# Six heads instead of four through VectorE's subtraction, in two graphs of every four

## The chip, the cores and the metric

The kernel runs on one core of a Trainium2 chip. The metric is the device time of one execution in microseconds (us). Engines are named as the profile names them: PE is TensorE (PEld its weight loads), DVE is VectorE, ACT is ScalarE, POOL is GpSimd, SP the engine that issues most DMAs.

## The reference

`x` holds 128 graphs of 128 nodes with 128 features. The output is attention inside each graph, then a mixture of experts per node, both with a residual. Only the attention matters here:

```
xn     = layernorm(x)
q,k,v  = xn @ Wq + bq, xn @ Wk + bk, xn @ Wv + bv        # 8 heads of 16
scores = einsum('bhqd,bhkd->bhqk', q, k) / sqrt(16)
scores = where(adj > 0, scores, -9e15)                    # per graph, 128 x 128 per head
attn   = softmax(scores, axis=-1)
out    = einsum('bhqk,bhkd->bhqd', attn, v)
x      = x + out @ Wo + bo
```

After it come a router (top 2 of 8 experts), a shared expert, the routed experts and a combination of their outputs.

## The kernel before, in words

The attention phase (`attention_phase`) handles the 128 graphs in 32 groups of four. Every engine runs its own written-out program, `step(g, q)`, for each group `g`; `pair_blocks` calls it for groups 0 to 3 written out, for groups 4 to 29 in a loop of two groups per turn (26 groups), and for the last two written out. Inside a step, `j` = 0 to 3 are the four graphs, called here the first to the fourth. The order on each engine is the order in the code; engines meet at semaphores only.

For each graph `t` the path of the softmax is:

- PE makes the scores of all eight heads in four PSUM banks, `S`: L815 (product of keys and queries, negated) and L818 (adds the mask). It first waits for `sub_done` and `direct_done` of the graph before (L811, L812), since `S` has one buffer. In the first graph of a group it also waits for the group's mask, `mask_ready` (L810).
- DVE takes the minimum of each head's negated scores (L524, in `softmax_shift`), and then subtracts: for the heads 0 to `SHIFTED`-1 it writes minimum minus score to `probs` (L527, one instruction), which ends with `sub_done`.
- ACT meanwhile takes the other heads straight from `S`, one exponential per head with the minimum as its bias (L684), which ends with `direct_done`. Later, after copying transposed probabilities (L690), it takes the exponential of the subtracted heads in one instruction (L694).
- In the next graphs PE transposes the probabilities (L827, L864 into `PT`, copied to `pT` by ACT in L679 and L690), multiplies them with the values (L853 into `OD`, copied to `oT` by L697), and turns the result (L836 into `ON`).

Between these stand the other tasks of the group. They share one PSUM bank `M0`: in the first graph the router's logits (L785), in the second the output projection of two groups ago (`out`, L767 and L771), in the third the queries and keys of the next group (`Q`, `K`, L737), in the fourth its values (`V`, L743), which have to wait until ACT has emptied the keys out of the bank (L649, two instructions).

DVE's other work follows the subtraction of each graph. First graph: the attention's normalisation (L511, L515), then the layernorm statistics of group g+2 (L388, L396). Second: the residual (L477, waits for `out`), then `choose`, six small instructions (L538 to L551). Third: normalisation, second statistics (L491, L499). Fourth: `place` (L557, L559, L563), the mask of the next group (L505), and `low_output` (L483, waits for ACT's L639). PE's product with the values (L853) in the fourth graph waits for L557 through `slot_terms` (L850), because both use the bank `OD`.

Of the kernel before, what the change touches and what calls it, by code (L numbers as in the profile page):

```python
# [5 lines left out]
ALU = mybir.AluOpType  # L6
# [8 lines left out]
P = 128  # L15
# [3 lines left out]
H = 8  # L19
# [1 line left out]
VW = 2 * HD  # L21
HH = H // 2
NEG = -9000000000000000.0
SHIFTED = 4
EPS = 1e-5
E = 8
EA = E + 1
# [24 lines left out]
def attention_phase(nc, ctx, d, x_res, x_rows, row_words, logits, rt, row_sent, xT_dram, slots_dram):  # L52
# [36 lines left out]
    probs = sb("probs", [P, 2, H, P])  # L89
# [20 lines left out]
    smin = sb("smin", [P, H])  # L110
# [26 lines left out]
    s = {n: sem(n) for n in names}  # L137
# [243 lines left out]
    def _(dve):  # L381
# [135 lines left out]
                              rden[:, :, :].rearrange("p j h -> p (j h)").unsqueeze(2).to_broadcast([P, 2 * H, HD]),  # L517
                              ALU.mult).then_inc(s["norm_done"], 1)

        def softmax_shift(t, b):  # L520

            wait(dve, "s_ps", t + 1)
            wait(dve, "sub_done", t)
            dve.tensor_reduce(smin[:].rearrange("p (r e) -> p r e", e=2), S_heads, AX_X, ALU.min).then_inc(s["min_done"], 1)  # L524
            wait(dve, "min_done", t + 1)
            wait(dve, "pt_ps", 2 * (t - 1))
            dve.tensor_tensor(probs[:, b, 0:SHIFTED].rearrange("p (r e) k -> p r e k", e=2),  # L527
                              smin[:, 0:SHIFTED].rearrange("p (r e) -> p r e", e=2).unsqueeze(3).to_broadcast([P, SHIFTED // 2, 2, P]),
                              S_heads[:, 0:SHIFTED // 2], ALU.subtract).then_inc(s["sub_done"], 1)

        def choose(g, q):

# [32 lines left out]
        def step(g, q):  # L565
            if isinstance(g, int) and g == -1:
                stats1(0, 0)
                gather1(0, 0)
                norm_first()
                projection_weights()  # L570
                stats1(1, 1)
                gather1(1, 1)
                mask(0, 0)
                router_weights()
                rank_tables()
                bias_pieces()
                return
            for j in range(GT):
                t = g * GT + j
                if has(t, 0, NT):  # L580
                    softmax_shift(t, j % 2)
                if j == 1 and has(g, 2):
                    residual(g - 2)
                if j == 3 and has(g, 4):
                    place(g - 4, q)
                if j % 2 == 0 and has(g, 1):
                    normalise((g - 1) * 2 + j // 2, g - 1, 1 - q, j)
                if j == 2 and has(g, 2):
                    stats2(g - 2)
                    gather2(g - 2)  # L590
                if j == 3 and has(g, -1):
                    mask(g + 1, 1 - q)
                if j == 3 and has(g, 1):
                    low_output(g - 1)
                if j == 1 and has(g, 4):
                    choose(g - 4, q)
                if j == 0 and has(g, -2):
                    stats1(g + 2, q)
                    gather1(g + 2, q)
# [22 lines left out]
    @nc_block.scalar  # L622
    def _(act):
        for dst, src in ((wq, d["Wq"]), (wk, d["Wk"]), (wv, d["Wv"]), (parity[:], d["parity"]),
                         (cols[:, 0:1], d["bq"].unsqueeze(1)), (cols[:, 1:2], d["bk"].unsqueeze(1))):
            act.dma_start(dst, src).then_inc(consts_proj, 16)
        act.wait_ge(consts_proj, 16 * N_PROJ)
        act.activation(parity_s[:], parity[:], ACT.Copy, scale=1.0 / (XS * WS)).then_inc(parity_scaled, 1)

        def high_half(g):  # L630
            wait(act, "xn_ready", g + 1)
            wait(act, "xnT_in", g * 16)
            act.activation(xn16[:, :, 0], xn[:], ACT.Copy).then_inc(s["xhi_done"], 1)

        def high_output(g):

            wait(act, "norm_done", (g + 1) * GT // 2)
            wait(act, "aT_in", g * 16)
            act.activation(at16[:, :, 0], attn[:, :, :, :].rearrange("p j h c -> p j (h c)"), ACT.Copy)\  # L639
                .then_inc(s["ahi_done"], 1)  # L640

        def evac(task, g, q):
            if task == "Q":
                wait(act, "q_ps", g + 1)
                act.activation(QT[:, q], M0[:, :], ACT.Identity, bias=qb[:], scale=-0.25 / (XS * WS)).then_inc(s["q_sb"], 1)
            elif task == "K":
                wait(act, "k_ps", g + 1)
                for e in range(2):
                    last = act.activation(KT[:, q, e], M0[:, :], ACT.Identity, bias=kb[:, e:e + 1], scale=parity_s[:, e:e + 1])  # L649
                last.then_inc(s["k_sb"], 1)  # L650
            elif task == "V":
                wait(act, "v_ps", g + 1)
                act.activation(V[:, q, :, :, 0:HD].rearrange("p j h c -> p (j h) c"),
                               M0[:, :].rearrange("p (j c) -> p j c", c=HD), ACT.Copy,
                               scale=1.0 / WS).then_inc(s["v_sb"], 1)
            elif task == "lg":
                set_up(act, g)
                wait(act, "lg_ps", g + 1)
                act.activation(logits[:, bass.ds(g * GT, GT), :], M0[:, 0:GT * E].rearrange("p (j e) -> p j e", e=E),
                               ACT.Copy, scale=1.0 / (XS * WS)).then_inc(s["lg_sb"], 1)  # L660

        def keep_transposed(t, half):
            wait(act, "pt_ps", 2 * t + half + 1)
            if half == 0:
                wait(act, "pv_ps", t - 1)
            return PT[:, :, :]

        def step(g, q):
            for j in range(GT):
                t = g * GT + j  # L670
                b = {0: ("V", g, q), 1: ("lg", g - 4, q), 2: ("Q", g + 1, 1 - q), 3: ("K", g + 1, 1 - q)}[j]
                if isinstance(g, int) and g == -1 and j == 0:
                    high_half(0)
                    act.wait_ge(bias_cols, 2)
                    act.wait_ge(parity_scaled, 1)
                if b and has(b[1]):
                    evac(*b)
                if has(t, 1, NT):
                    act.activation(pT[:, (j - 1) % 2, 0:HH], keep_transposed(t - 1, 0), ACT.Copy).then_inc(s["pt_sb"], 1)  # L679
                if has(t, 0, NT):  # L680
                    wait(act, "min_done", t + 1)
                    wait(act, "pt_ps", 2 * (t - 1))
                    for h in range(SHIFTED, H):
                        last = act.activation(probs[:, j % 2, h], S_heads[:, h // 2, h % 2], ACT.Exp,  # L684
                                              bias=smin[:, h:h + 1], scale=-1.0)
                    last.then_inc(s["direct_done"], 1)
                if j == 3 and has(g, 1):
                    high_output(g - 1)
                if has(t, 1, NT):
                    act.activation(pT[:, (j - 1) % 2, HH:H], keep_transposed(t - 1, 1), ACT.Copy).then_inc(s["pt_sb"], 1)  # L690
                if has(t, 0, NT):
                    wait(act, "sub_done", t + 1)
                    pr = probs[:, j % 2, 0:SHIFTED]
                    act.activation(pr, pr, ACT.Exp).then_inc(s["exp_done"], 1)  # L694
                if has(t, 2, NT):
                    wait(act, "pv_ps", t - 1)
                    act.activation(oT[:], OD[:, 0:2 * P].rearrange("p (a t) -> p a t", a=2), ACT.Copy).then_inc(s["o_sb"], 1)  # L697
                if j == 1 and has(g, -2) and not (isinstance(g, int) and g < 0):
                    high_half(g + 2)
                if isinstance(g, int) and g == -1 and j == 3:  # L700
                    high_half(1)

        def drain():
            evac("lg", NG - 4, 0)
            act.activation(pT[:, 1, 0:HH], keep_transposed(NT - 1, 0), ACT.Copy).then_inc(s["pt_sb"], 1)
            act.activation(pT[:, 1, HH:H], keep_transposed(NT - 1, 1), ACT.Copy).then_inc(s["pt_sb"], 1)
            for t in (NT - 2, NT - 1):
                wait(act, "pv_ps", t + 1)
                act.activation(oT[:], OD[:, 0:2 * P].rearrange("p (a t) -> p a t", a=2), ACT.Copy).then_inc(s["o_sb"], 1)
            act.wait_ge(last_aT_ps, 1)  # L710
            wait(act, "out_ps", NG - 1)
            act.activation(aT16[:, :, 0], last_aT, ACT.Copy).then_inc(s["ahi_done"], 1)
            for g in range(NG - 3, NG):
                evac("lg", g, g % 2)

        pair_blocks(act, step)
        drain()

# [940 lines left out]
```

## Time and profile before

| | |
|---|---|
| median of 3 runs | 1289.5 us (1286.26 to 1293.18) |
| the profiled execution: its own time, its span | 1284.22 us, 1282.2 us |
| PE busy | 1061.0 us, 83% of the span |
| DVE busy | 1007.3 us, 79% |
| ACT busy | 900.2 us, 70% |
| POOL busy | 862.9 us, 67% |

The attention phase is roughly the first 560 us of the span; the routed and shared experts fill the rest. A profile row of the timeline gives the start and the duration of an instruction (or of several of one kind that follow each other), its engine, line, and operands; in brackets stands how long the engine was idle just before it, and which instruction's end released it. "issue" in brackets means that the engine waited for nothing that the profile shows.

### The profile page before, as it was taken

The page shows a single profiled execution, that of the slowest core. Times are in us where ns is not written, and L with a number is a line of the kernel's source. Part 1 is how long each engine was busy: PE and PEld are TensorE (multiplying, and loading weights), DVE is VectorE, ACT ScalarE, POOL GpSimd, SP SyncE. Part 2 cuts the span into 40 slices and gives each one's busy share as a digit, 9 for nine tenths or more (in the row PEclk, how much of TensorE's full clock was granted, in tenths as well). Part 3 has the DMA queues.
Part 4 walks back from the last instruction along what each step waited for, and adds up shares of the span by engine and source line. Part 5 has one row for each costly group of instructions (what it writes and reads, how often), then busy time and mean ns, then how long its engine had stood idle before and what let it go on. Part 6 is the DMA issues. An engine that isn't in the chain of part 4 may idle for free. (4 is left out here: it accounts for less than half of the span.)

```text
span 1282.2 us, 40036 instructions
## 1 busy us (share of the span) xinstructions
PE 1061.0 (83%) x12584; PEld 765.9 (60%) x12585; DVE 1007.3 (79%) x2443; ACT 900.2 (70%) x1962; POOL 862.9 (67%) x894
## 2 busy tenths in 40 slices
PE   4899999999999999962789998899999999889100
PEld 2666666666666666641466776577777777778100
DVE  6688888888888888864577887677877777667498
ACT  3999999999999999950667886666666666567000
POOL 4267888888888888757667776277777777766200
PEclk9999999999999999995889999899999999999655
DMA  3355444444444443333346552544444444333398
GB/s 89 59 98 108 102 98 107 115 107 114 112 111 112 102 97 98 83 71 99 95 114 172 150 145 69 86 98 100 101 99 94 99 99 98 75 68 73 135 357 302
DMA packets 306212, 144.64 MB, mean 113 GB/s; under 512 B 224807, under 2 KB 284365, under 8 KB 306139
## 3 DMA queue, kind: packets, MB, share of 16 engines
q1 hardware_dynamic: 271738, 101.31, 34.7%
q0 software_dynamic: 16896, 33.86, 8.1%
q10 hardware_dynamic: 17504, 8.59, 2.3%
q8 instruction: 34, 0.56, 0.2%
q14 instruction: 40, 0.32, 0.1%
HBM read 47.95 MB, written 54.04 MB: 80 GB/s over the span
## 5 line engine op out<-in xcount | busy, mean ns | idle before, releaser
L1463 POOL DMA_INDIRECT pairs_dram<-x_rows x272 | 279.1, 1026 | 124.1 <-issue 80.9
L1141 ACT ACTIVATE hid<-Z,biases 128x512 f32<-128x512 f32 (+1 forms) x336 | 207.9, 631 | 139.7 <-PE Z L1109 101.4
L1156 DVE SCALAR_TENSOR_TENSOR h<-hid,h 128x512 f16<-128x512 f32 (+1 forms) x288 | 183.7, 650 | 54.4 <-ACT h L1132 49.5
L1121 PEld LDWEIGHTS Y<-w,h 128*128 128x128 f16 x3168 | 185.5, 99 | 27.5 <-issue 9.9
L1121 PE MATMUL Y<-w,h 128*128 (+1 forms) x3168 | 192.6, 220 | 11.0 <-DVE h L1156 9.5
L524 DVE TENSOR_REDUCE smin<-S 128x8 f32<-128x1024 f32 x128 | 156.6, 1223 | 25.5 <-PE S L818 25.2
L1254 POOL DMA_INDIRECT slots_dram<-x_rows,pair_slot x128 | 131.8, 1030 | 47.7 <-issue 24.2
L684 ACT ACTIVATE probs<-S,smin 128x128 f32<-128x128 f32 x512 | 147.9, 387 | 21.2 <-DVE smin L524 18.1
L1109 PE MATMUL Z<-x_rows,w 128*128 128x512 f16 (+1 forms) x720 | 150.1, 355 | 10.4 <-DMA x_rows<-slots_dram 5.9
L352 POOL DMA_INDIRECT slots_dram<-x_rows,pair_slot x116 | 118.5, 1022 | 31.6 <-issue 23.0
L1132 ACT ACTIVATE h<-hid 128x512 f16<-128x512 f32 (+1 forms) x176 | 105.8, 601 | 20.8 <-ACT hid L1141 5.5
L815 PE MATMUL S<-KT,QT 32*128 32x256 f32 x1024 | 92.4, 428 | 28.8 <-ACT probs L684 23.5
L1121 PE MATMUL Y<-w,x_rows 128*128 x1632 | 102.6, 221 | 7.9 <-DVE x_rows L1516 7.4
L1121 PEld LDWEIGHTS Y<-w,x_rows 128*128 128x128 f16 x1632 | 97.2, 99 | 17.8 <-issue 9.9
L1156 DVE SCALAR_TENSOR_TENSOR x_rows<-hid,x_rows 128x512 f16<-128x512 f32 (+1 forms) x160 | 97.1, 619 | 13.0 <-ACT x_rows L1132 10.0
L1109 PEld LDWEIGHTS Z<-x_rows,w 128*128 x720 | 66.5, 100 | 65.2 <-issue 16.1
L527 DVE TENSOR_TENSOR probs<-smin,S 128x512 f32<-128x512 f32 x128 | 88.1, 688 | 14.4
L1516 DVE SCALAR_TENSOR_TENSOR x_rows<-Y,logits 128x512 f32<-128x512 f32 (+1 forms) x80 | 48.9, 612 | 63.0 <-DMA pairs_dram<-x_rows 52.0
L679 ACT ACTIVATE pT<-PT 128x512 f32<-128x512 f32 x127 | 77.2, 608 | 24.2 <-PE PT L827 20.7
L690 ACT ACTIVATE pT<-PT 128x512 f32<-128x512 f32 x127 | 79.9, 629 | 7.9 <-PE PT L864 7.9
L694 ACT ACTIVATE probs<-probs 128x512 f32<-128x512 f32 x128 | 85.2, 666 | 0.0
L864 PE MATMUL PT<-ident,probs 128*128 128x128 f32 x508 | 80.3, 280 | 2.4 <-ACT pT L679 1.3
(222 smaller groups left out, 2163.4 us busy)
## 6 DMA issues: line engine op xcount, KB each, us to landing
y_pairs<-pairs_dram SPq DMA_DIRECT2D x32, 512.0 KB, 6.0
x_res<-in_x_dram SPq DMA_DIRECT2D x32, 256.0 KB, 3.4
adj<-in_adj_dram SPq DMA_DIRECT2D x32, 256.0 KB, 3.2
xT_dram<-xT SPq DMA_DIRECT2D x32, 256.0 KB, 3.7
xTu<-xT_dram SPq DMA_DIRECT2D x32, 256.0 KB, 3.4
out_dram<-x_res ACTq DMA_DIRECT2D x16, 512.0 KB, 10.7
pairs_dram<-x_rows POOLq DMA_INDIRECT x272
slots_dram<-x_rows,pair_slot POOLq DMA_INDIRECT x256, 2.3
```

The lines of the kernel that those rows point to most:

```text
L352: pool.indirect_dma_start(slots_dram, bass.IndirectOffsetOnAxis(ap=rt.pair_slot[:, g * GT + j, 0:1], axis=0), row_words[:, g * GT + j, :], ...
L524: dve.tensor_reduce(smin[:].rearrange("p (r e) -> p r e", e=2), S_heads, AX_X, ALU.min).then_inc(s["min_done"], 1)
L527: dve.tensor_tensor(probs[:, b, 0:SHIFTED].rearrange("p (r e) k -> p r e k", e=2), smin[:, 0:SHIFTED].rearrange("p (r e) -> p r e", e=2).u ...
L684: last = act.activation(probs[:, j % 2, h], S_heads[:, h // 2, h % 2], ACT.Exp, bias=smin[:, h:h + 1], scale=-1.0)
L815: pe.matmul(S_heads[:, r], QT[rows, q, j * P:(j + 1) * P], KT[rows, q, :, j * P:(j + 1) * P], start=True, stop=False)
L1109: mm = pe.matmul(self.bank(b, c)[:, 0:w], self.w1[:, k, :, c * P:(c + 1) * P][:, e, :], self.xT[:, b, m, 0:w], start=n == 0, stop=n == 2)
L1121: mm = pe.matmul(self.Y[:, b % 2, j], self.piece(b)[:, k, c, j * P:(j + 1) * P], self.w2[:, m, :, c][:, e, :], start=c == 0 and n == 0, st ...
L1132: act.activation(self.piece(b)[:, 0, c, 0:w], self.hid[:, c, 0:w], ACT.Copy, scale=HS).then_inc(self.hi_done, 1)
L1141: act.activation(self.hid[:, c, 0:w], self.bank(b, c)[:, 0:w], ACT.Gelu, bias=bias[:, c:c + 1], scale=1.0 / (XS * WS)).then_inc(self.gelu_ ...
L1156: dve.scalar_tensor_tensor(out=self.piece(b)[:, 1, c, 0:w], in0=self.hid[:, c, 0:w], scalar=HS, in1=self.piece(b)[:, 0, c, 0:w], op0=ALU.m ...
L1254: pool.indirect_dma_start(slots_dram, bass.IndirectOffsetOnAxis(ap=rt.pair_slot[:, t, k:k + 1], axis=0), row_words[:, t, :], None).then_in ...
L1463: pool.indirect_dma_start(pairs_dram, bass.IndirectOffsetOnAxis(ap=pair_of[n][:, j:j + 1], axis=0), y_sb[n % NY][:, j], None, bounds_check ...
```

## The change

`SHIFTED` becomes a table with one number for each graph of a group, (6, 4, 4, 6). In the first and fourth graph of every group DVE subtracts for six heads (128x768 in place of 128x512 elements), ACT takes two heads directly in place of four, and ACT's merged exponential covers six heads in place of four. The second and third graph stay as they were.

```diff
-SHIFTED = 4
+SHIFTED = (6, 4, 4, 6)
...
-        def softmax_shift(t, b):
+        def softmax_shift(t, b, n):
...
-            dve.tensor_tensor(probs[:, b, 0:SHIFTED].rearrange("p (r e) k -> p r e k", e=2),
-                              smin[:, 0:SHIFTED].rearrange("p (r e) -> p r e", e=2).unsqueeze(3).to_broadcast([P, SHIFTED // 2, 2, P]),
-                              S_heads[:, 0:SHIFTED // 2], ALU.subtract).then_inc(s["sub_done"], 1)
+            dve.tensor_tensor(probs[:, b, 0:n].rearrange("p (r e) k -> p r e k", e=2),
+                              smin[:, 0:n].rearrange("p (r e) -> p r e", e=2).unsqueeze(3).to_broadcast([P, n // 2, 2, P]),
+                              S_heads[:, 0:n // 2], ALU.subtract).then_inc(s["sub_done"], 1)
...
-                    softmax_shift(t, j % 2)
+                    softmax_shift(t, j % 2, SHIFTED[j])
...
-                    for h in range(SHIFTED, H):
+                    for h in range(SHIFTED[j], H):
...
-                    pr = probs[:, j % 2, 0:SHIFTED]
+                    pr = probs[:, j % 2, 0:SHIFTED[j]]
```

No instruction changes its place; some change their size or number. On DVE, in the loop's fourth graph, this is the piece between the minimum and the first instructions of `place`:

```order
 L524 TENSOR_REDUCE smin<-S 128x8
 L142 REGISTER_ALU
-L527 TENSOR_TENSOR probs<-smin,S 128x512
+L527 TENSOR_TENSOR probs<-smin,S 128x768
 L557 TENSOR_TENSOR eq<-OD,pick 128x32
 L559 TENSOR_REDUCE pick<-pick 128x8
```

The subtraction grows by half, and all of `place`, and the mask behind it, stand after it. On ACT, in the loop's fourth graph, this is what stood between the keys' copy and the values' copy before:

```order
L649 ACTIVATE KT<-M,kb,parity_s 128x512 x2
L142 ISA
L679 ACTIVATE pT<-PT 128x512
L142 REGISTER_ALU
L684 ACTIVATE probs<-S,smin 128x128 x4
L142 REGISTER_ALU
L142 ISA
L639 ACTIVATE at<-attn 128x4x128
L142 REGISTER_ALU
L690 ACTIVATE pT<-PT 128x512
L694 ACTIVATE probs<-probs 128x512
```

And the same place now:

```order
L649 ACTIVATE KT<-M,kb,parity_s 128x512 x2
L142 ISA
L679 ACTIVATE pT<-PT 128x512
L142 REGISTER_ALU
L684 ACTIVATE probs<-S,smin 128x128 x2
L142 REGISTER_ALU
L142 ISA
L639 ACTIVATE at<-attn 128x4x128
L142 REGISTER_ALU
L690 ACTIVATE pT<-PT 128x512
L694 ACTIVATE probs<-probs 128x768
```

Two direct exponentials are gone, the merged one has half as much again, and both lie behind the keys' copy in the engine's order.

## Rows read from the trace of the kernel before

**Rows 1.** Busy time and share of each engine in the whole span (page).

```profile
PE 1061.0 (83%) x12584; PEld 765.9 (60%) x12585; DVE 1007.3 (79%) x2443; ACT 900.2 (70%) x1962; POOL 862.9 (67%) x894
```

**Rows 2.** One group of the loop: its length, busy time of each engine, clock.

```profile
324.26:341.23 16.97, 15.57 (x200) 11.06 (x201) 14.93 (x42) 15.38 (x40) 13.99 (x16) 1.00 0.44 108
```

**Rows 3.** Instructions by line and shape, 200 to 400 us: busy, mean, idle.

```profile
L684 ACT ACTIVATE probs<-S,smin 128x128 f32<-128x128 f32 x192 | 55.5, 386 | 7.5 <-DVE smin L524 6.0
L527 DVE TENSOR_TENSOR probs<-smin,S 128x512 f32<-128x512 f32 x48 | 33.0, 688 | 6.2
L694 ACT ACTIVATE probs<-probs 128x512 f32<-128x512 f32 x47 | 31.3, 667 | 0.0
L697 ACT ACTIVATE oT<-OD 128x256 f32<-128x256 f32 x47 | 19.8, 420 | 0.0
L515 DVE TENSOR_TENSOR attn<-ON,rden 128x256 f32<-128x256 f32 x24 | 10.2, 424 | 0.8
```

**Rows 4.** Timeline, first graph of that group up to the second's scores.

```profile
324.26 0.71 PE L815 MATMUL S<-KT,QT 32*128 32x256 f32 x8 [0.20 <-issue]
325.56 1.23 DVE L524 TENSOR_REDUCE smin<-S 128x8 f32<-128x1024 f32 x1 [0.27 <-PE S L818]
326.82 1.14 ACT L684 ACTIVATE probs<-S,smin 128x128 f32<-128x128 f32 x4
326.92 0.69 DVE L527 TENSOR_TENSOR probs<-smin,S 128x512 f32<-128x512 f32 x1
328.11 0.71 PE L815 MATMUL S<-KT,QT 32*128 32x256 f32 x8 [0.44 <-ACT probs L684]
```

**Rows 5.** Timeline, second graph up to the third's scores.

```profile
329.42 1.21 DVE L524 TENSOR_REDUCE smin<-S 128x8 f32<-128x1024 f32 x1
330.66 1.14 ACT L684 ACTIVATE probs<-S,smin 128x128 f32<-128x128 f32 x4 [0.23 <-DVE smin L524]
330.75 0.83 PE L771 MATMUL M<-wo,aT 128*128 128x128 f16 x12
330.75 0.69 DVE L527 TENSOR_TENSOR probs<-smin,S 128x512 f32<-128x512 f32 x1
331.42 0.61 PE L864 MATMUL PT<-ident,probs 128*128 128x128 f32 x4
331.77 0.69 DVE L477 SCALAR_TENSOR_TENSOR x_res<-M,x_res 128x512 f32 x1 [0.33 <-PE M L771]
331.96 0.71 PE L815 MATMUL S<-KT,QT 32*128 32x256 f32 x8
```

**Rows 6.** Timeline, third graph up to the keys' copy.

```profile
334.12 1.22 DVE L524 TENSOR_REDUCE smin<-S 128x8 f32<-128x1024 f32 x1
335.38 1.14 ACT L684 ACTIVATE probs<-S,smin 128x128 f32<-128x128 f32 x4 [0.31 <-DVE smin L524]
335.62 0.81 PE L737 MATMUL M<-xnT,wk 128*128 128x512 f16 x3
336.67 0.71 PE L815 MATMUL S<-KT,QT 32*128 32x256 f32 x8 [0.24 <-ACT probs L684]
337.65 1.48 ACT L649 ACTIVATE KT<-M,kb,parity_s 128x512 f32<-128x512 f32 x2
```

**Rows 7.** Timeline, fourth graph up to the next group's first scores.

```profile
339.19 0.84 PE L743 MATMUL M<-wv,xnT 128*128 128x128 f16 x12 [0.51 <-ACT KT L649]
339.92 0.18 DVE L557 TENSOR_TENSOR eq<-OD,pick 128x32 f32<-128x32 f32 x1
340.41 0.64 PE L853 MATMUL OD<-pT,V 128*32 128x128 f32 x16
340.45 0.43 DVE L505 TENSOR_SCALAR negmask<-adj 128x512 bf16<-128x512 f32 x1
341.21 1.12 DVE L483 TENSOR_TENSOR at<-attn,at 128x512 f16<-128x512 f32 x1 [0.33 <-ACT at L639]
341.23 0.71 PE L815 MATMUL S<-KT,QT 32*128 32x256 f32 x8 [0.18 <-issue]
```

## The prediction, made before the changed kernel ran

> **What bounds the kernel now.** The page comes first: no engine fills the span [rows 1], but that share averages the attention with the experts, and only the attention changes. So the next view is one group of the loop by itself. In its 16.97 us, PE is busy 15.57, ACT 15.38, DVE 14.93 [rows 2]. That none is full and three are nearly so says that the group is paced by a chain that passes from engine to engine, not by one of them. The timeline gives that chain. It is to be read by the waits in brackets: who waits, and for whom.
>
> First graph: scores at 324.26, minimum at 325.56 (DVE had waited 0.27 for the scores), direct exponentials from 326.82 to 327.96, subtraction from 326.92 to 327.61, second scores at 328.11 after PE had waited 0.44 for ACT [rows 4]. So PE waits for the later of subtraction and direct exponentials, and that is ACT, by 0.35; PE starts 0.15 after ACT's end.
>
> Second graph: the output product ends at 331.58, DVE's residual starts at 331.77 after an idle 0.33 [rows 5]. Then `choose` keeps DVE until the third minimum at 334.12, which is when the third scores, begun at 331.96, have long been there [rows 5, 6].
>
> Third: direct exponentials, released by that minimum, from 335.38 to 336.52, fourth scores at 336.67; then on ACT its queue up to the keys' copy at 337.65 [rows 6]. Fourth: the value product at 339.19 waits 0.51 for the keys' copy, and behind it on PE follow the product with V at 340.41 and the next group's scores at 341.23 [rows 7].
>
> So the chain is: first scores, minimum, ACT's direct part, second scores, output product, residual and `choose`, third minimum, ACT's direct part and its queue to the keys' copy, value product, next scores. The direct part of the fourth graph is not on it: it comes after the keys' copy on ACT, and PE's next scores waited only for "issue" (0.18), not for ACT [rows 7].
>
> **The change, part by part.** *DVE.* 128x256 from PSUM costs 424 ns, 128x512 costs 688 [rows 3], so another 256 elements cost 0.26: the subtraction goes from 0.69 to 0.95, twice a group. *ACT.* Four direct exponentials span 1.14, one takes 0.386 [rows 3, 4], so each further one adds (1.14 - 0.39) / 3 = 0.25, and two fewer free 0.50. The merged exponential grows by 256 elements: 667 against 420 ns for 256 [rows 3] makes 0.25. ACT's gain is 0.25 a graph, 0.5 a group. The direct part now spans 0.64.
>
> The bias that does the subtraction in the direct form costs ACT nothing beside the fixed cost of another instruction, says the Trainium skill ("ScalarE: Activation LUTs", What happens when an exp ACTIVATE runs, and What ACT_TABLE_LOAD costs: scale and bias are a free affine step; 280 ns plus 0.833 ns an element with a pointer bias, 93 ns of overlap back to back). It speaks against the change, which makes DVE do what ACT gets free. By its figures (estimate) ACT would gain 2 x 0.294 - 0.213 = 0.375 a graph against the 0.25 of the rows; the sum below would be the same by both, since ACT's gain stands in no term of it.
>
> *Step 1, second scores.* The subtraction now ends at 326.92 + 0.95 = 327.87, the direct part at 327.46. With the 0.15 that PE took after ACT, the second scores start at 328.02 in place of 328.11: 0.09 gained. The trace shows no start of PE that only DVE released; if it takes 0.03 (ACT's start after the minimum's end, 326.79 [rows 4]) the gain is 0.21, if 0.31 (PE's product with V after L557, 340.10 to 340.41 [rows 7]) it is a loss of 0.07. I take 0.15, since it is the same engine with the same wait.
>
> *Step 2, DVE's second minimum.* DVE has no idle time between the first subtraction and the second minimum at 329.42, which carries no wait [rows 5]. So it starts 0.26 later, at 329.68; the second direct part ends at 332.06 and the third scores start at 332.21, 0.25 late. Who waits for that? The third minimum does not: it comes at 334.12, long after the scores. The residual does not either: the second subtraction ends at 331.44 + 0.26 = 331.70, and the output product, 0.09 early by step 1, releases the residual at 331.68. The idle 0.33 takes the 0.26. So the residual, `choose` and the third minimum come at 331.70 and 334.05, 0.07 early. If it weren't for that idle time, step 2 would cost the whole 0.26. PE does have work behind the third scores: its key product (335.62 to 336.43) comes 0.25 late and ends at 336.68. Scores can start some 0.07 before the work ahead of them ends (331.96 against 332.03 [rows 5]), so at 336.61; by ACT, 0.07 early, they would start at 336.60. Both are just ahead of the 336.67 of before [rows 6]. The keys' copy on ACT, and with it the value product, move up by 0.07.
>
> *Step 3, the fourth graph.* Minimum and subtraction begin 0.07 early, the subtraction ends 0.26 - 0.07 = 0.19 late. Behind it wait L557 (end 340.10, now 340.29) and the mask (end 340.88, now 341.07). PE's product with V needs the first, its next scores need the second. Before, these started 0.31 and 0.35 after DVE's ends [rows 7]. If those gaps were PE's own order, PE keeps its 0.07 and the group ends at 341.16; if they are what PE needs after DVE, it ends at 341.42. With the 0.15 of step 1 the product with V starts at 340.44 and the scores, 0.82 behind it as before, at 341.26. I take that value, 0.03 late, as the brackets name no DVE wait there. What ACT saves here (0.25) ends in ACT's idle time: the keys' copy is ahead of it, the minimum behind it waits for PE. `low_output` no longer waits its 0.33 for ACT [rows 7], so DVE is free for the next minimum although it began the mask later.
>
> *Sum.* A group changes by +0.03, between -0.07 and +0.19; 26 groups of the loop: +0.8, between -1.8 and +4.9. Step 1's bounds move only the upper end: a gain of 0.21 is capped at 0.07 by DVE in step 2, and a loss of 0.07 adds 0.14 to each group, which makes it +8.6. The six groups outside the loop have the same edits with less work on DVE: at best each gains the 0.19 by which a subtraction of 0.95 that begins with a direct part of 1.14 ends before it, at worst it loses 0.26; -1.1 to +1.6 in all, taken as 0. The profiled execution's own 1284.2 becomes 1285.0; the median of the runs lies 5.3 above it, so I forecast 1290 against 1289.5. What a measurement of this kernel can tell from no change is about 0.5%, 6.4 us.
>
> **Rivals.** *Slower: DVE becomes the pace.* If the third minimum is late by the second subtraction's 0.26, because the residual has its wait for other reasons than the product's end, and the mask passes its 0.26 on to the next scores, the whole added 0.52 lands in each of 26 groups: +13.5, 1303. For it: DVE has no idle time from the first subtraction to the residual, and only 0.27, 0.33 and 0.33 of bracketed idle time in the group [rows 4, 5, 7]. Against it: these add up to more than 0.52. It decides once the idle time ahead of the residual is under 0.26.
>
> *Faster: ACT is the pace.* PE waited for ACT in [rows 4, 6, 7], and ACT is 91% busy in the group. If the 0.5 that it saves came through, 32 groups give -16, 1273.5. Against it: in the first graph the subtraction's end at 327.87 takes the place of ACT's at 327.96, and in the fourth the saving lies behind the keys' copy. By the page's rule for additions (the same page, Rules for kernel authors: use VectorE for them, not ScalarE) the move is right in kind, which this rival needs; by the page's 0.375 it would be 24 and 1265.5.
>
> **Chances and range.** The forecast's case 0.68, DVE as the pace 0.18, ACT as the pace 0.14. The forecast's own range is the bounds, -2.9 to +10.2 at their far ends, less likely all together; with -3 to +6 and the spread of the runs about their median (-3.2, +3.7) it is 1283 to 1299. That leaves out 0.32, so the range reaches to the slower case: 1283 to 1303. Of the forecast's case some 0.04 lies above 1296 and 0.01 below 1283. So: faster by over 0.5% 0.15, within 0.5% 0.63, slower 0.22.
>
> **What would show it.** Subtractions of 128x768 near 0.95. The second scores released by DVE, not ACT, some 0.1 sooner after the first scores. The second minimum 0.25 later after the second scores' end. The idle time before the residual shrunk from 0.33 to under 0.1. The fourth graph's product with V and next scores at most 0.2 later after the value product. ACT's waits longer in the first and fourth graph, the group between 16.9 and 17.2. I am wrong on the slow side if the residual has no idle time before it and the third minimum comes over 0.1 later after the first scores; wrong on the fast side if the value product comes over 0.2 sooner after the group's first scores.

## The result, and the profile after

The changed kernel takes 1314.1 us (median of 4 runs, 1309.3 to 1316.3) against 1289.9 us: a ratio of 1.018, 95% interval 1.014 to 1.022. The forecast was 1290, range 1283 to 1303. The profiled execution of the changed kernel is slower than its median (1316.3 us, with a span of 1314.3), and that of the kernel before was faster than its own, so the traces differ by 32 us where the medians differ by 24.

The page first: busy time by engine, to be held against [rows 1].

```profile
PE 1062.5 (81%) x12584; PEld 767.1 (58%) x12585; DVE 1050.4 (80%) x2443; ACT 886.1 (67%) x1834; POOL 860.3 (65%) x894
```

ACT lost 14.1 us, DVE gained 43.1. The larger subtraction explains 64 x 0.267 = 17.1 of that; the other 26 us of DVE are new and not work that the change moved. One group of the loop shows the same (columns as in [rows 2]):

```profile
324.34:342.59 18.25, 15.70 (x200) 11.13 (x201) 16.50 (x42) 14.95 (x36) 14.02 (x16) 1.00 0.41 101
```

The group grew from 16.97 to 18.25, by 1.28, and 26 groups of that make 33 us, the whole difference of the traces. DVE's busy time grew by 1.57, of which 0.53 is the two subtractions. The groups by line and shape, 200 to 400 us, say which instructions hold the rest. First the changed kernel:

```profile
L684 ACT ACTIVATE probs<-S,smin 128x128 f32<-128x128 f32 x130 | 38.9, 378 | 12.0 <-DVE smin L524 10.5
L815 PE MATMUL S<-KT,QT 32*128 32x256 f32 x352 | 31.4, 423 | 22.2 <-DVE negmask L505 13.0 <-ACT probs L684 6.3 <-DVE probs L527 2.9
L527 DVE TENSOR_TENSOR probs<-smin,S 128x768 f32<-128x768 f32 x21 | 20.0, 955 | 2.8
L694 ACT ACTIVATE probs<-probs 128x768 f32<-128x768 f32 x22 | 18.7, 852 | 0.0
L505 DVE TENSOR_SCALAR negmask<-adj 128x512 bf16<-128x512 f32 x11 | 14.1, 1284 | 0.0
L541 DVE TENSOR_TENSOR eq<-logits,top 128x32 f32 x11 | 10.2, 932 | 1.1
```

Then two lines of the kernel before that the prediction did not look at:

```profile
L541 DVE TENSOR_TENSOR eq<-logits,top 128x32 f32 x11 | 5.4, 489 | 1.1
L505 DVE TENSOR_SCALAR negmask<-adj 128x512 bf16<-128x512 f32 x12 | 5.1, 423 | 0.0
```

The subtraction (955 ns) is what was expected. But the mask, L505, which the change doesn't touch, went from 423 to 1284 ns, and L541, the second instruction of `choose`, from 489 to 932. The others of `choose` take some 190 ns, L543 with as many elements (128x32) among them, so L541 seems to have held a wait inside its duration before the change already. The line of the scores, L815, now names the mask as what ended its largest idle time.

Where the two stand is to be read from the timeline of the changed kernel, with POOL's rows beside DVE's. POOL runs a program of its own in each group. DVE's statistics of the first graph (L388, L396) release its L308, L310, L314 and L318, which normalise the input of a later group. Those of the third graph (L491, L499) release L328 to L342 in `split`, with L331 and L335 among them. L318 and L335 each multiply 128x512 elements by a factor per node:

```profile
324.34 0.71 PE L815 MATMUL S<-KT,QT 32*128 32x256 f32 x8 [1.19 <-DVE negmask L505]
...
326.99 0.95 DVE L527 TENSOR_TENSOR probs<-smin,S 128x768 f32<-128x768 f32 x1
...
328.00 0.71 PE L815 MATMUL S<-KT,QT 32*128 32x256 f32 x8 [0.26 <-DVE probs L527]
...
329.68 1.19 DVE L524 TENSOR_REDUCE smin<-S 128x8 f32<-128x1024 f32 x1
...
331.63 0.69 DVE L477 SCALAR_TENSOR_TENSOR x_res<-M,x_res 128x512 f32 x1
...
332.19 0.71 PE L815 MATMUL S<-KT,QT 32*128 32x256 f32 x8 [0.27 <-ACT probs L684]
...
332.34 1.04 POOL L318 TENSOR_TENSOR xn<-xn,rs 128x512 f32<-128x512 f32 x1
...
332.52 0.91 DVE L541 TENSOR_TENSOR eq<-logits,top 128x32 f32 x1
...
334.39 1.23 DVE L524 TENSOR_REDUCE smin<-S 128x8 f32<-128x1024 f32 x1
...
336.93 0.71 PE L815 MATMUL S<-KT,QT 32*128 32x256 f32 x8 [0.27 <-ACT probs L684]
...
340.92 1.04 POOL L335 TENSOR_TENSOR xn<-xn,rs2s 128x512 f32<-128x512 f32 x1
340.95 1.29 DVE L505 TENSOR_SCALAR negmask<-adj 128x512 bf16<-128x512 f32 x1
...
342.59 0.71 PE L815 MATMUL S<-KT,QT 32*128 32x256 f32 x8 [1.17 <-DVE negmask L505]
```

And of POOL and L541 in the kernel before, which [rows 5 to 7] leave out:

```profile
332.08 1.04 POOL L318 TENSOR_TENSOR xn<-xn,rs 128x512 f32<-128x512 f32 x1
...
332.65 0.52 DVE L541 TENSOR_TENSOR eq<-logits,top 128x32 f32 x1
...
339.49 1.03 POOL L331 TENSOR_TENSOR xn<-x_res,mv 128x512 f32<-128x512 f32 x1
...
340.67 1.11 POOL L335 TENSOR_TENSOR xn<-xn,rs2s 128x512 f32<-128x512 f32 x1
```

In both kernels L541 ends 0.05 behind POOL's L318 (333.12 and 333.17 before, 333.38 and 333.43 after). The mask began 0.22 ahead of POOL's L335 before (340.45 [rows 7] against 340.67). Now it begins 0.03 behind it, and ends 0.28 behind L335's end (341.96, 342.24). This gave the theory that the experiments test: certain instructions of DVE and of POOL exclude each other, the one that begins first runs on, and the other's duration contains the wait for it. By place, the change of +1.28 a group is -0.19 up to the second scores (3.66 after the first, 3.85 before), +0.34 to the third, +0.03 to the fourth (so +0.18 up to there), and +1.10 from there to the next group.

### The profile page after: what moved, and what is told of

It reads as the page before. It is cut to its first block and busy times, and to the rows that moved or that the text cites. A ratio compares the mean times of both kernels' runs of the same rounds, so it can differ in the third digit from the quotient of the medians.

```text
span 1314.3 us, 39908 instructions
## 1 busy us (share of the span) xinstructions
PE 1062.5 (81%) x12584; PEld 767.1 (58%) x12585; DVE 1050.4 (80%) x2443; ACT 886.1 (67%) x1834; POOL 860.3 (65%) x894
## 5 line engine op out<-in xcount | busy, mean ns | idle before, releaser
L1463 POOL DMA_INDIRECT pairs_dram<-x_rows x272 | 275.4, 1012 | 125.9 <-issue 87.5
L815 PE MATMUL S<-KT,QT 32*128 32x256 f32 x1024 | 92.4, 428 | 59.2 <-DVE negmask L505 29.4
L684 ACT ACTIVATE probs<-S,smin 128x128 f32<-128x128 f32 x384 | 114.9, 378 | 35.4 <-DVE smin L524 31.6
L679 ACT ACTIVATE pT<-PT 128x512 f32<-128x512 f32 x127 | 77.1, 607 | 59.9 <-PE PT L827 59.7
L527 DVE TENSOR_TENSOR probs<-smin,S 128x768 f32<-128x768 f32 (+1 forms) x128 | 105.1, 821 | 14.3
L815 PEld LDWEIGHTS S<-KT,QT 32*128 32x128 f32 x1024 | 42.9, 184 | 91.4 <-DVE probs L527 50.4
L694 ACT ACTIVATE probs<-probs 128x768 f32<-128x768 f32 (+1 forms) x128 | 95.9, 750 | 0.4 <-DVE probs L527 0.4
L853 PE MATMUL OD<-pT,V 128*32 128x128 f32 x2016 | 81.2, 278 | 1.7 <-DVE eq L557 0.7
```

The costliest lines, as they stand in the source:

```text
L527: dve.tensor_tensor(probs[:, b, 0:n].rearrange("p (r e) k -> p r e k", e=2), smin[:, 0:n].rearrange("p (r e) -> p r e", e=2).unsqueeze(3). ...
L815: pe.matmul(S_heads[:, r], QT[rows, q, j * P:(j + 1) * P], KT[rows, q, :, j * P:(j + 1) * P], start=True, stop=False)
L1463: pool.indirect_dma_start(pairs_dram, bass.IndirectOffsetOnAxis(ap=pair_of[n][:, j:j + 1], axis=0), y_sb[n % NY][:, j], None, bounds_check ...
```

## The experiments

Three theories were tested. *Collisions*: as above. *Pace*: DVE's added time costs by itself, wherever it stands (the prediction's slower rival). *Other*: the mask is long for a reason apart from POOL, such as a transfer. Each kernel was timed against the kernel before on the same chip.

**One graph's part at a time.** First only the first graph:

```diff
-SHIFTED = (6, 4, 4, 6)
+SHIFTED = (6, 4, 4, 4)
```

> Table (6, 4, 4, 4): only the first graph's part of the change. The theory of the two collisions (DVE and POOL exclude each other in certain pairs of instructions): the second statistics' release of POOL comes 0.26 us later, L541 in choose ends later with POOL's L318, so a group grows by 0.15 to 0.27; the fourth graph keeps its order against POOL, so the mask L505 stays near 0.43 us: in all +4 to +7 us, 1288 to 1291 by the profiled execution of before (1284.2). The rival that DVE is the pace, by its added time wherever it stands: half of the change's +30, so +15. The rival that the mask is slowed by something that has nothing to do with POOL: no number, but the mask stays at 0.43 only by chance.

Measured: 1293.9 against 1288.3, ratio 1.0038 (1.0023 to 1.0054). The timeline of this kernel:

```profile
335.83 1.04 POOL L318 TENSOR_TENSOR xn<-xn,rs 128x512 f32<-128x512 f32 x1
335.96 0.95 DVE L541 TENSOR_TENSOR eq<-logits,top 128x32 f32 x1
...
344.19 0.43 DVE L505 TENSOR_SCALAR negmask<-adj 128x512 bf16<-128x512 f32 x1
344.41 1.10 POOL L335 TENSOR_TENSOR xn<-xn,rs2s 128x512 f32<-128x512 f32 x1
```

L541 is as long as in the change and ends 0.04 behind L318; the mask keeps its lead of 0.22 and its 0.43 us. Then only the fourth graph:

```diff
-SHIFTED = (6, 4, 4, 6)
+SHIFTED = (4, 4, 4, 6)
```

> Table (4, 4, 4, 6): only the fourth graph's part. The theory of the collisions: the mask starts 0.26 later, just behind POOL's L335 (0.22 after it before), and ends 0.25 to 0.3 us behind L335's end, 1.2 to 1.3 us long; the next scores wait for it, a group grows by 0.9 to 1.1: +23 to +29 us. L541 stays near 0.5. The rival that DVE's added time is the pace: +15, half of the change.

Measured: 1312.9, ratio 1.0182 (1.0155 to 1.0209), as much as the whole change.

```profile
339.39 1.04 POOL L335 TENSOR_TENSOR xn<-xn,rs2s 128x512 f32<-128x512 f32 x1
339.42 1.30 DVE L505 TENSOR_SCALAR negmask<-adj 128x512 bf16<-128x512 f32 x1
...
341.11 0.71 PE L815 MATMUL S<-KT,QT 32*128 32x256 f32 x8 [1.22 <-DVE negmask L505]
```

The same 0.26 us of DVE costs 5.5 us in one graph and 24 in the other. Pace alone would have made them alike. (The two add up to 28 us by their ratios, and the interval of the whole change reaches to 29.)

**A delay without any head.** Small memsets on DVE ahead of the mask, in the kernel before:

```diff
+    pad = sb("pad_dve", [P, 4])
...
                 if j == 3 and has(g, -1):
+                    for n in range(4):
+                        dve.memset(pad[:, n:n + 1], 0.0)
                     mask(g + 1, 1 - q)
```

> The kernel before (four heads everywhere) with four one-column memsets on DVE ahead of the mask in the fourth graph, 0.06 us each, some 0.24 in all. Theory of the collisions: no head moved and hardly any work added, but the mask now starts behind L335's start (0.22 after the mask's before), so it lasts 1.2 to 1.3 us and a group grows by 0.8 to 1.1: +20 to +29 us. The rival that DVE's added work is the pace: 0.24 a group at the most, +6, and by the idle time that DVE has behind the mask nearer to 0.

> The same with two memsets, some 0.12 us. Theory of the collisions: the mask still starts ahead of L335 (0.22 of room before, 0.1 left), so it stays near 0.43 us and the time within 3 us of before: a step between two and four memsets. The rival of DVE's added work: half of what four memsets cost.

Measured: four, 1290.5, ratio 1.0018 (1.0008 to 1.0027); two, 1288.1, ratio 1.0003 (0.9992 to 1.0014). The expectation for four missed, because the dose was too small: they took 0.08 together and not 0.24, and left the mask a lead of 0.11 in this group.

```profile
343.75 0.08 DVE L594 MEMSET pad_dve<- 128x1 f32 x4
343.86 0.43 DVE L506 TENSOR_SCALAR negmask<-adj 128x512 bf16<-128x512 f32 x1
343.97 1.21 POOL L336 TENSOR_TENSOR xn<-xn,rs2s 128x512 f32<-128x512 f32 x1
```

(L506 is the mask and L336 is L335 here, by an added line.) Here POOL's instruction is the one that waits: 1.21 in place of 1.04. So the same with twelve:

> The kernel before with twelve one-column memsets ahead of the mask; four of them moved it by 0.11, with 0.11 left, so twelve should move it by 0.25 to 0.35, past L335's start. Theory of the collisions: a step where four made +2: the mask lasts 1.2 to 1.3, a group grows by 0.8 to 1.1, +20 to +29 us. Rival of DVE's added time: 0.3 a group at most, +3 to +8, in proportion to the four.

Measured: 1317.4, ratio 1.0225 (1.0207 to 1.0243).

```profile
340.01 1.04 POOL L336 TENSOR_TENSOR xn<-xn,rs2s 128x512 f32<-128x512 f32 x1
340.05 1.28 DVE L506 TENSOR_SCALAR negmask<-adj 128x512 bf16<-128x512 f32 x1
...
341.68 0.71 PE L818 MATMUL S<-KT,QT 32*128 32x256 f32 x8 [1.27 <-DVE negmask L506]
```

The lead of the mask's start over POOL's instruction varies a little between groups; over 18 groups of each trace (150 to 450 us; 17 for twelve memsets) it was 0.22 to 0.24 in the kernel before; 0.16 to 0.23 with two memsets, where nothing was measurable; 0.10 to 0.20 with four, at +2 us. With twelve the mask started 0.03 to 0.19 behind POOL, at +29 us. Most of that is a switch and not a slope, and no head was moved.

**Order alone.** The changed kernel, all its work on DVE, with POOL told to come second:

```diff
+            wait(pool, "mask_ready", min(g + 4, NG))
             wait(pool, "rs2_done", g + 1)
             wait(pool, "xc2_done", g + 1)
             pool.tensor_tensor(xc2[:], xc2[:], rs2s[:].unsqueeze(2).to_broadcast([P, GT, P]),
```

> The changed kernel with one wait more: POOL holds L335 back until DVE's mask of that group is done, so POOL comes second. All heads and all of DVE's work are as in the change. Theory of the collisions: the mask is back at 0.43 us, the next scores no longer wait for it, and what is left of the +30 is the part through L541, +5 to +8 us over before, as with the first graph alone. POOL starts L335 some 0.3 later, which its idle time ahead of L308 (2.6) takes. The rival that DVE's added time is the pace: no gain, still +24 to +30.

Measured: 1293.6 against 1288.3, ratio 1.0057 (1.0031 to 1.0084).

```profile
343.95 0.71 PE L816 MATMUL S<-KT,QT 32*128 32x256 f32 x8 [0.26 <-ACT probs L685]
...
347.99 0.43 DVE L506 TENSOR_SCALAR negmask<-adj 128x512 bf16<-128x512 f32 x1
...
348.50 1.42 POOL L336 TENSOR_TENSOR xn<-xn,rs2s 128x512 f32<-128x512 f32 x1 [0.69 <-DVE negmask L506]
348.77 0.71 PE L816 MATMUL S<-KT,QT 32*128 32x256 f32 x8 [0.33 <-DVE negmask L506]
```

(Here L506, L336 and L816 are the mask, POOL's multiplication and the scores.) The mask is back at 0.43, and POOL waits 0.69. One wait on POOL gives back 16 to 19 of the 24 us (by the ratios and by the medians). The transfers and DVE's work are those of the change, so *other* falls with this run. POOL's L336 lasts 1.42 here because another DVE instruction got in first, `low_output` (L484 here): it takes 0.68 in this kernel and 1.08 to 1.12 in the kernel before and in the change. So it collides as well, but the minimum behind it waits for PE anyway.

The time came out as expected, but the next scores still wait for the mask, as their bracket says, where the expectation had them free of it. So *pace* doesn't fall. From the fourth scores to the next group's first this group takes 4.82 (343.95 to 348.77), against 4.56 before and 5.66 in the change: of the 1.10 that the change added there, 0.84 was the collision, and 0.26 is the mask's own lateness, which reaches the next scores in full. Over the loop's 26 groups, measured from scores to scores, a group takes 16.94 before, 17.19 with the first graph's part alone, 17.44 in this run and 18.25 in the change. That makes 0.25 for the first graph's part, 0.25 for the fourth's lateness and 0.81 for its collision. The 0.50 that stay are 13 us in this trace, while the time is only 5 to 7 us over the kernel before (interval 4 to 11). In the traces of this case the stretch behind the attention lasts from 722 to 732 us (722 in this one, 726 before), and no run shows why.

**Both collisions taken away.** The mask moves to ACT, in the first graph, and the statistics that release POOL's L308 to L318 move ahead of the normalisation:

```diff
...
+                if j == 0 and has(g, -2):
+                    stats1(g + 2, q)
+                    gather1(g + 2, q)
...
-                if j == 3 and has(g, -1):
-                    mask(g + 1, 1 - q)
...
+            act.activation(negmask[:, q], adj[:, q], ACT.Identity, bias=far[:], scale=NEG).then_inc(s["mask_ready"], 1)
...
```

with `far` a column of 9e15, which gives the same mask for the reference's adjacency of zeros and ones. Four heads everywhere:

> The kernel before (four heads everywhere) with both collisions taken away: the mask is made on ACT in the first graph (an activation with scale and bias, some 0.63 us, in idle time ahead of L679), and the statistics L388, L396 stand ahead of the normalisation L511, which releases POOL 0.67 earlier. Theory of the collisions: L541 falls from 0.5 to 0.19, the third minimum comes 0.3 earlier, and the next scores no longer wait for any mask: a group shrinks by 0.3 to 0.5, -8 to -13 us. The rival that DVE is the pace would gain too, by the 0.43 of the mask, -11: this run does not tell the two apart, it is for a better kernel.

Measured: 1274.0 against 1288.3, ratio 0.990 (0.987 to 0.993), the fastest kernel here, at the far end of what was expected. With the change's table:

> The same two moves in the changed kernel (6, 4, 4, 6). Theory of the collisions: the whole +30 goes, and the first graph's gain of 0.1 may come through: as the run with four heads everywhere, within 4 us. The rival of DVE's pace: DVE does 0.53 more a group than in that run, so +14 over it.

Measured: 1281.4, ratio 0.9950 (0.9932 to 0.9968): the 24 us are gone, and 7 more of the kernel before; but 7 over the table of fours, where at most 4 were expected. With the first graph's part only:

> Both moves with the table (6, 4, 4, 4). With neither collision left, the first graph's part is what the prediction's step 1 made it: second scores 0.1 earlier, nothing given back: 0 to -3 us against both moves with four heads everywhere (1274). If DVE's added time costs by itself: +3 to +7 against that run, half of the +7 that (6, 4, 4, 6) had over it.

Measured: 1274.5 against 1287.2, ratio 0.9916 (0.9891 to 0.9941). That is the ratio of the table of fours within its interval, so without these collisions the first graph's part neither gains nor loses measurably, and most of the 7 is the fourth graph's. The traces say the same less sharply: a group of the loop takes 16.54 with the table of fours, 16.65 with the first graph's part, 16.83 with both. In the last of these kernels, the one with the change's table, PE's product with V (L862) starts right after the first instruction of `place` (L559), which follows the larger subtraction:

```profile
323.41 0.18 DVE L559 TENSOR_TENSOR eq<-OD,pick 128x32 f32<-128x32 f32 x1
...
323.74 0.64 PE L862 MATMUL OD<-pT,V 128*32 128x128 f32 x16
```

0.15 behind it, where the table of fours leaves 0.30 (336.12 with 0.18, product at 336.60). So part of *pace* is true: 0.29 of the added 0.53 us a group stay with neither of the two collisions left.

**Each move alone**, in the kernel before:

> The kernel before with the statistics ahead of the normalisation in the first graph, nothing else. Theory of the collisions: POOL's L318 ends 0.67 earlier, L541 falls to 0.19, the third minimum comes 0.3 earlier; but the mask then starts 0.3 earlier against POOL, inside L331, and waits for its end, so most of the 0.3 is lost at the next scores: -2 to -8 us. If only DVE's work counts: 0, since the order changes and no work does.

> The kernel before with the mask made on ACT in the first graph, nothing else. L541 still waits for L318. Theory of the collisions: the mask had lost nothing to POOL before, so only what the next scores waited for it can come back, 0 to 0.25 a group (PE's gap ahead of those scores): 0 to -6 us. If DVE's work is the pace: -11.

Measured against 1287.2: statistics first 1281.3, ratio 0.9960 (0.9947 to 0.9974); mask on ACT 1282.2, ratio 0.9959 (0.9942 to 0.9975). In the first, L541 fell to the length of its like. Its expectation had the mask wait inside L331, and that was wrong: the mask got in ahead of L335 all the same, by 0.15:

```profile
304.46 0.43 DVE L505 TENSOR_SCALAR negmask<-adj 128x512 bf16<-128x512 f32 x1
304.61 1.17 POOL L335 TENSOR_TENSOR xn<-xn,rs2s 128x512 f32<-128x512 f32 x1
...
329.01 1.04 POOL L318 TENSOR_TENSOR xn<-xn,rs 128x512 f32<-128x512 f32 x1
...
330.27 0.19 DVE L541 TENSOR_TENSOR eq<-logits,top 128x32 f32 x1
```

So the collision at L541 cost the kernel before some 6 us already. The second gained nearly as much as its expectation allowed at most. Its trace shows where, in these rows (L824 the scores, L862 the product with V):

```profile
303.42 0.71 PE L824 MATMUL S<-KT,QT 32*128 32x256 f32 x8 [0.24 <-ACT probs L691]
...
307.16 0.65 PE L862 MATMUL OD<-pT,V 128*32 128x128 f32 x16
307.74 0.71 PE L824 MATMUL S<-KT,QT 32*128 32x256 f32 x8
```

The next scores come 0.58 after the product's start, where the kernel before had 0.82 (340.41 to 341.23 [rows 7]). So those 0.24 were a wait for the mask already, though the bracket said "issue". This holds for every second group; in the others, at the turn of the loop, the stretch from the fourth scores on is 4.57 in both kernels.

## Why the prediction was wrong

**What bounds the kernel** was read rightly as a chain over engines, but it left POOL out. POOL stood in the rows with its busy time alone [rows 1, 2], and none of the brackets shown named it as a releaser. The runs show that a wait of this kind is in no bracket: it is inside the duration of the instruction that waits.

**Prices** were right or near: subtraction 0.95 (955 ns), direct part 0.64 (0.62 in the first graph, 0.69 in the fourth), merged exponential 0.85 against the 0.92 worked out.

**Step 1** was right in kind and small in size. The second scores came 3.66 after the first, 0.19 sooner, where 0.09 was forecast: PE started 0.06 after the subtraction's end (327.94, 328.00), not 0.15. That lies near the 0.03 of the prediction's lower bound.

**Step 2** failed at one sentence: that the third minimum comes with the residual. The second minimum was late by 0.18, where 0.26 was forecast (5.34 after the first scores, 5.16 before), and the residual was early, by 0.22 where 0.07 was forecast (7.29 against 7.51). But the statistics that were 0.18 late release POOL's L308, L310, L314 and L318, and in no trace here that has them overlap does L541 end before L318. So the delay went round by POOL and came back at the third minimum: 10.05 after the first scores against 9.86. The idle time ahead of the residual was gained for nothing. This step was worth 5.5 us (the first graph alone). The prediction's own sign of being wrong on the slow side came true here: no idle time before the residual, and the third minimum over 0.1 later.

**Step 3** is the one that decided. It took the mask as 0.43 us that start later, and bounded the next scores at 0.19 late. Its start was forecast well: 4.02 after the fourth scores against 3.78. But in those 0.24 lies the start of L335, at 4.00 before and 3.99 after. The mask lost 0.86 us to it, the next scores waited 1.17, and 24 us followed, with the 0.26 of plain lateness among them. The step failed a second time, at its choice between two readings. It took the next scores as 0.03 late, because the brackets named no DVE wait, and left 0.19 as the bound for the case that PE needs those 0.35 us after the mask. That case was the true one: the next scores start 0.35 to 0.42 after the mask's end in each of 18 groups of the kernel before, and 0.35 to 0.36 in the change, where the bracket names the mask. With POOL held back they came 0.26 later (0.21 at the loop's turn), with the mask on ACT 0.24 sooner in every second group. The wait for L557 was sized rightly: 0.15 where DVE releases PE (340.63 to 340.78).

**Rivals.** The slower rival had the sign and, by its condition, half the mechanism: the idle time ahead of the residual did vanish. Its second condition held as well: the mask passes its 0.26 on to the next scores. Its price, 0.52 a group, is near the 0.50 that are left in the loop with POOL second. What it lacked is the rest, the 0.81 a group that the mask waits for POOL, and its reason isn't DVE's pace alone: the same 0.26 us costs 5.5 or 24 us by its place, and the first graph's part goes round by POOL. That ACT's saving would come to nothing was right. The Trainium skill has a rule that fits all this ("SBUF — State Buffer", Who interferes with whom): VectorE and GpSimd share a pair of SBUF ports as an exclusive lock; a `tensor_scalar` can take both ports, a `tensor_tensor` with two SBUF inputs needs the shared read port, and the order of issue decides which of the two engines blocks. The traces agree on the exclusion and on the order: the mask with 0.43 or 1.28 us, L541 with 0.19, 0.5 or 0.93, POOL's L335 with 1.04 when first and 1.21 behind the mask. That the ports are the reason stands in the Trainium skill alone; no run here shows it. The prediction didn't weigh it; the row that calls for it was in the trace of the kernel before (L541, 489 ns for 128x32 elements, where its like take 190).

## What to carry to other kernels

Before delaying an instruction of VectorE, look at what GpSimd runs at that time: an instruction whose duration differs from others of its form, or that ends just behind GpSimd's, may be waiting inside its duration, and no bracket says so. A small delay there is a switch: a lead of 0.10 to 0.20 us cost 2 us in all, and a start just behind GpSimd's cost about 1.1 us in every group. Nor does "issue" in a bracket show that nothing was waited for: hold the gap against a run in which the suspected releaser has been moved. The remedy is to set the order, by a wait on the engine with slack, or to move the instruction to another engine or time; here this made a kernel 1.0% faster than the one before, and the moved heads on top of it made it 7 us slower again.

## What the runs showed of the hardware

- The mask's 128x512 tensor_scalar from SBUF takes 0.43 us alone; behind a GpSimd tensor_tensor it ended 0.28 to 0.29 us after that one's end in the three groups shown (341.96 and 342.24, 340.43 and 340.72, 341.05 and 341.33).
- GpSimd's 128x512 tensor_tensor (L335) takes 1.04 us when it is first; when it is second it ended 0.89 to 0.90 us after VectorE's instruction did (340.88 and 341.78, 344.29 and 345.18, 349.02 and 349.92).
- PE's start behind the VectorE instruction that released it differs by the wait: 0.06 us behind the subtraction (327.94 to 328.00), 0.15 behind L557 (340.63 to 340.78), 0.35 behind the mask (342.24 to 342.59). Behind ScalarE's direct part it was 0.11 for the weights and 0.15 for the product (327.96 to 328.07 and 328.11).
- Four one-column memsets on VectorE in a row take 0.08 us in all, twelve some 0.30; one alone takes 0.06.
